# Eight staging tiles for transposed weights, remade plan constants, and feed-forward pieces held behind the last attention step

**Trace summary.** One profiled execution on the slowest core, in us unless ns is written; L12 is line 12 of the kernel. 1 busy time (PEld: TensorE's weight loads), 2 busy tenths in 40 slices (PEclk: granted clock), 3 DMA queues, 4 the chain that ended last, 5 costly groups with the idle time before them and its releaser, 6 DMA issues.

```text
span 2074.7 us, 39016 instructions; the slowest of 8 cores (2039.4 to 2074.7 us)
## 1 busy us (share of the span) xinstructions
PE 1759.4 (85%) x15872; PEld 837.8 (40%) x15872; DVE 825.0 (40%) x1585; ACT 1343.9 (65%) x1402; POOL 230.5 (11%) x334
## 2 busy tenths in 40 slices
PE   1244388898999999989999999999999999998597
PEld 1232343343344444434444444444444444444243
DVE  2444974274336332723235332353221622212532
ACT  2346675436654776558866888769988789887020
POOL 1121200030002000300012000120000300000100
PEclk9655699999999999999999999999999999999799
DMA  9898875366625562555426444365532643321322
GB/s 193 192 204 241 259 189 118 88 138 141 151 52 152 142 148 65 124 133 141 113 67 177 123 126 100 82 172 129 128 85 67 168 118 110 80 70 45 109 85 41
DMA packets 145728, 262.82 MB, mean 127 GB/s; under 512 B 16656, under 2 KB 82192, under 8 KB 145552
## 3 DMA queue, kind: packets, MB, share of 16 engines
q1 hardware_dynamic: 120672, 171.05, 31.8%
q0 software_dynamic: 24880, 89.27, 19.0%
HBM read 202.46 MB, written 57.80 MB: 125 GB/s over the span
## 4 chain that ended last, share of the span: by engine, by line
PE 64%; DMA 12%; ACT 8%; DVE 8%; issue 8%; POOL 0%; SPq 0%; DVEq 0%; POOLq 0%; ACTq 0%
PE ps_f L626 18%; PE ps_av L575 16%; PE ps_s L554 14%; PE ps_f L614 14%; DMA scr_w<-stg 6%; DMA w1c<-scr_w 4%; ACT g L674 3%; ACT PT L661 3%; DVE stat L712 2%; DMA scr_v<-xn 1%; ACT L661 1%; ACT L674 1%; DVE y_win L743 1%; PE ps_f L600 1%; DVE hst L820 1%
## 5 line engine op out<-in xcount | busy, mean ns | idle before, releaser
L661 ACT ACTIVATE PT<-ps_s 128x1024 bf16<-128x1024 f32 (+3 forms) x1152 | 1052.0, 951 | 504.7 <-PE ps_s L554 502.7
L575 PE MATMUL ps_av<-vt,PT 128*128 128x65 bf16 x8448 | 470.3, 198 | 112.2 <-DVE PT L737 58.4
L614 PE MATMUL ps_f<-xn2f,w1c 128*128 128x512 bf16 x2048 | 506.9, 387 | 29.5 <-DMA w1c<-scr_w 25.7
L626 PE MATMUL ps_f<-w2r,g 128*128 128x512 bf16 x2048 | 503.1, 380 | 0.2 <-DVE o L829 0.2
L575 PEld LDWEIGHTS ps_av<-vt,PT 128*128 128x128 bf16 x8448 | 329.9, 99 | 366.3 <-issue 248.3
L820 DVE TENSOR_SCALAR hst<-ps_f,stat 128x512 f32<-128x512 f32 x256 | 207.0, 809 | 510.3 <-PE ps_f L614 441.9
L554 PE MATMUL ps_s<-kq,kt 64*128 64x512 bf16 x1792 | 356.1, 394 | 22.8 <-ACT PT L661 21.3
L614 PEld LDWEIGHTS ps_f<-xn2f,w1c 128*128 128x128 bf16 x2048 | 183.0, 99 | 214.6 <-issue 43.7
L626 PEld LDWEIGHTS ps_f<-w2r,g 128*128 128x128 bf16 x2048 | 177.0, 98 | 157.0 <-issue 1.1
L554 PEld LDWEIGHTS ps_s<-kq,kt 64*128 64x128 bf16 x1792 | 86.1, 93 | 267.8 <-issue 151.8
L829 DVE TENSOR_TENSOR o<-ps_f,b2b 128x512 f32<-128x512 f32 x64 | 44.2, 691 | 324.2 <-PE ps_f L626 324.2
(11 more groups left out here) (52 smaller groups left out, 901.4 us busy)
## 6 DMA issues: line engine op xcount, KB each, us to landing
w1c<-scr_w SPq DMA_DIRECT2D x256, 256.0 KB, 2.9
vt<-scr_v SPq DMA_DIRECT2D x288, 130.0 KB, 2.6
xr<-x_in POOLq DMA_DIRECT2D x60, 512.0 KB, 8.2
kt<-scr_k SPq DMA_DIRECT2D x224, 128.0 KB, 2.8
w1raw<-w_in SPq DMA_DIRECT2D x32, 512.0 KB, 9.8
w2raw<-w_in SPq DMA_DIRECT2D x32, 512.0 KB, 6.9
out<-xr POOLq DMA_DIRECT2D x32, 512.0 KB, 4.0
out<-o POOLq DMA_DIRECT2D x32, 512.0 KB, 6.1
```

The source lines that it names most:

```text
L575: mm = pe.matmul(ps_av[:, h, 66 * qb:66 * qb + 65], PT[s % 3][:, h, P * qb:P * (qb + 1)], vt[n % NB][:, kc % 4, 65 * h:65 * h + 65], start ...
L614: mm = pe.matmul(ps_f[b], w1c[chunk % 4][:, c, :], xn2f[w % 2][:, c, :], start=(c == 0), stop=(c == 7))
L626: mm = pe.matmul(ps_f[b], g[:, k, P * t:P * (t + 1)], w2r[:, k, 512 * dh:512 * (dh + 1)], start=(k == 0), stop=(k == 31))
L661: act.activation(PT[s % 3][:, :, c0:512], ps_s[s % 2][:, :, c0:512], AF.Exp, bias=-SHIFT, scale=0.125)._wait_ge(s_sc, s + 1).then_inc(s_ex ...
```

**Starting point.**

- time, median of 2 runs: 2072.43 us (2067.77 to 2077.09)
- profiled execution: its own time, span of its slowest core: 2076.23 us, 2074.7 us
- busy on that core: TensorE, ScalarE, VectorE: 1759.4, 1343.9, 825.0 us
- second-layer matmuls (L626), busy of 2048: 503.1 us
- first-layer matmuls (L614), busy of 2048: 506.9 us
- mean DMA rate over the span: 127 GB/s

**Computes.**

```python
def attn(x):                       # x: [8, 4096, 1024], 16 heads of 64, q = k = v = x
    w = einsum('bhqd,bhkd->bhqk', q, k) / sqrt(64)
    w = softmax(where(causal, w, min))
    return einsum('bhqk,bhkd->bhqd', w, v)

def ffn(x, w1, b1, w2, b2):        # w1: [4096, 1024], w2: [1024, 4096]
    bw1 = mean(abs(w1), axis=1) * sign(w1)
    h = gelu(einsum('bsd,hd->bsh', x, bw1) + b1)
    bw2 = mean(abs(w2), axis=1) * sign(w2)
    return einsum('bsh,dh->bsd', h, bw2) + b2

x = x + layernorm(attn(layernorm(x)))
x = x + layernorm(ffn(layernorm(x), w1, b1, w2, b2))
```

**Modification.**

`STAGE[7]` goes from 0 to 60; it enters `late`, which now spreads window 6's pieces up to 60 steps past the last attention step. Staging for turned w1 tiles grows from two tiles to eight: the four `w1c` tiles, which are otherwise filled only after all stores, and four slices of `xn2f[1]`, which window 1 fills first; the plan gets a rule that window 1's tiles are turned only after the 32nd weight tile. The waits move with the buffers. Five durations of the model change: a vector operation costs 0.08 us less, sign work on ScalarE 0.92 or 1.95 us, an exponential 0.1 + 0.82 us, a weight load 2.6 us, and the limit on ScalarE's backlog for sign work is 2.2 us (it was 1.2).

```diff
-STAGE = (20, 20, 22, 22, 24, 24, 26, 0)
-LOAD_AT, LOAD, AHEAD = 12.0, 2.2, 0.6
+STAGE = (20, 20, 22, 22, 24, 24, 26, 60)
+LOAD_AT, LOAD, AHEAD, GATE = 12.0, 2.6, 0.6, 2.2
...
-        dve = max(dve, at) + cost
+        dve = max(dve, at) + cost - 0.08
...
+            if kind == "st" and w == 1 and turned < 32:
+                continue
...
-            if (... LOAD_AT + LOAD * (i + 1) <= pe and act <= pe + 1.2
+            if (... LOAD_AT + LOAD * (i + 1) <= pe and act <= pe + GATE
...
-                act = max(act, pe) + (2.25 if i % 2 else 1.05)
+                act = max(act, pe) + (1.95 if i % 2 else 0.92)
...
-        act += 0.17 + 0.853 * (512 - c0) / 512
+        act += 0.1 + 0.82 * (512 - c0) / 512
...
-    stg1 = [at(f"stg1_{i}", [P, 8, P], BF16, 2048 * i) for i in range(2)]
+    stg1 = w1c + [xn2f[1][:, 2 * i:2 * i + 2, :].rearrange("p a (b q) -> p (a b) q", q=P) for i in range(4)]
...
-    s_w1st = [sem(f"s_w1st{i}") for i in range(2)]
+    s_w1st = [sem(f"s_w1st{i}") for i in range(8)]
...                                   # ScalarE, first gelu
-                    if w == 0 and b == 0:
-                        for i in range(2):
-                            act.wait_ge(s_w1st[i], 16 * 16)
...                                   # VectorE, "t2"
+                    if w == 1 and t == 0:
+                        for i in range(4, 8):
+                            dve.wait_ge(s_w1st[i], 16 * 4)
...                                   # VectorE, "w1b"
-                    if hc >= 2:
-                        dve.wait_ge(s_w1st[hc % 2], 16 * (hc // 2))
-                    dve.tensor_copy(stg1[hc % 2].rearrange("p c q -> p (c q)"), ps_fb[b]
+                    if hc >= 8:
+                        dve.wait_ge(s_w1st[hc % 8], 16 * (hc // 8))
+                    dve.tensor_copy(stg1[hc % 8].rearrange("p c q -> p (c q)"), ps_fb[b]
...                                   # GpSimd, "w1b"
-                    pool.dma_start(out=scr_w1[hc], in_=stg1[hc % 2]).then_inc(s_w1st[hc % 2], 16)
+                    pool.dma_start(out=scr_w1[hc], in_=stg1[hc % 8]).then_inc(s_w1st[hc % 8], 16)
...                                   # SyncE, after the last "w1b"
-                    for i in range(2):
-                        sp.wait_ge(s_w1st[i], 16 * 16)
+                    for i in range(8):
+                        sp.wait_ge(s_w1st[i], 16 * 4)
                     for n in range(4):
                         load_w1c(n)
```

More of the change, by code:

```diff
@@ L196, in try_prep @@
         if i < 64:
-            if (turned >= i - (1 if i < 32 else 3) and LOAD_AT + LOAD * (i + 1) <= pe and act <= pe + 1.2
+            if (turned >= i - (1 if i < 32 else 3) and LOAD_AT + LOAD * (i + 1) <= pe and act <= pe + GATE
                     and (i % 2 or dve <= pe + 1.2)):
                 order.append(("w1a", i) if i < 32 else ("w2a", (i - 32) // 4, i % 4))
-                act = max(act, pe) + (2.25 if i % 2 else 1.05)
+                act = max(act, pe) + (1.95 if i % 2 else 0.92)
                 sign_done[i] = act + 0.1
```

**Outcome.** Change in run time: -1.1%.

The changed kernel took 2049.7 us (median of 11 runs) against 2069.93 us (10 runs) for the kernel before: a ratio of 0.9893, 95% interval 0.9869 to 0.9917, about 22 us. On a second chip, where the kernel before took 2087.09 us, the same kernel had a ratio of 0.9941 (0.9912 to 0.9970). The gain is about 1% on the first chip and 0.6% on the second, and at most half of the 45 us that was forecast. Ratios, and the three times at the very end of this text, leave disturbed runs out; other medians take all runs.

A forecast was written before the change was run, and what follows sets the result against it. TensorE was taken as bound by its own work except at the start and the last handover, so time taken out there comes off the end: 2072 - 25 - 20 = 2027 us, range 1992 to 2062.

The forecast's parts named there:

- 25 us at the start: Start, weights turned and stored: eight staging tiles nearly end the waits for stores; 25 us won, bounded near 38 us.
- 20 us at the handover: Handover to the last window's feed-forward: 27 us of pieces moved behind the last attention step, about 20 us won.
- VectorE's 91.8 us: First 260 us: VectorE's waits for stores of the two staging tiles, which should nearly vanish with eight tiles.
- The forecast's cap: Start: four slices of 207 us at 208 GB/s would take 169 us at 255, bounding the gain near 38 us.
- The plan holds 27 of 128 pieces behind the last attention step.: End: STAGE's new last entry makes the plan hold 27 of window 6's 128 pieces there, 27 us in all.
- They leave a stretch where TensorE is the limit.: Last window's attention: the held pieces, 27 us in all, come out of a stretch that TensorE limits.
- the 0.98 us of busy time taken from the page: Length of a piece, four second-layer matmuls, from the page's 503.1 us over 2048 matmuls.
- And enter one where it waits.: Handover: the pieces enter a stretch where TensorE waits 26.8 us for normalised tiles.
- the 8 us that were taken for extra work of VectorE: Handover: VectorE, which makes the normalised tiles, gets some 8 us of extra evictions and statistics.

**Why the prediction was half right.**

It forecast 2027 us, 45 us under the 2072 it started from, in two terms: 25 us at the start, where the weights are loaded, turned on TensorE and stored, and 20 us at the handover from the last window's attention to its feed-forward. The measured gain is 22 us (ratio 0.9893, interval 0.9869 to 0.9917) and 12 us on a second chip (0.9941). The time lay within its range; the size did not, and the largest certain part of the gain was in neither term.

**The main cause of the outcome.** The remade order of work made the last three windows shorter, by 9 us on the first chip (836.7 to 827.4) and by 7 us on a third chip, where the new order on the two old staging tiles took 827.5 us and the old order on eight tiles 834.6. Of the 20 us at the end only 2.6 came: the last window's attention went from 302.1 to 299.8 us and the part behind it from 161.7 to 161.4. What is left for the start and windows 2 to 4 is, by subtraction, 13 us on the first chip and 3 on the second (estimates: 22 and 12 less 9).

**The start: waits for stores vanish, DMA bytes cap what that is worth.** The wait vanished as forecast, VectorE's 91.8 us became none, and the bytes are the limit behind it, but 25 us was too much. With the eight tiles alone, on the third chip, TensorE's turning of w1 waited 71.2 us for signs (the sign tiles that ScalarE makes from raw w1), the chain of work that ended last went 37.8% through loads of raw w1 tiles where it had gone 39.2% through stores, and the ratio was 0.9963 (0.9914 to 1.0012). On that same chip, with the new order, two staging tiles ended window 1 at 394.5 us and eight at 392.6, although VectorE waited 78.6 us for stores in the first and never in the second. A run with 8.4 MB of useless loads beside the weights moved 45.90 MB on core 0 in the first 200 us, against 45.22 without them on the same chip, and ended window 1 34.1 us later: there the bytes bind. The forecast's cap took 255 GB/s for the whole start. Before, the cores moved 205 to 221 GB/s over the first 200 us; with the change they moved 226 to 239 on the first chip and 215 to 226 on the second. At core 0's 226 the 41.50 MB of before take 184 us, 16 us less than 200 (an estimate), not 38. The Trainium skill says under "Perfetto Trace Analysis", "Identifying the Most-Contended Engine", that the occupancy of the DMA engines is misleading and that the rate should be judged instead. The trace agrees: a share of 0.97 went with 205 GB/s and one of 1.00 with 255, so it was the run with more bytes, not the share, that settled it.

**"The plan holds 27 of 128 pieces behind the last attention step."** A piece is four matmuls of the feed-forward, and window 6's pieces are what can fill the handover. This is the step that failed first. It was worked out from `late`, the function that the last entry of STAGE enters. But `late` only says when a piece must come; the loop of `plan` also places one wherever its model finds TensorE with nothing to do, and that model gives TensorE 0.66 us a step and ScalarE 0.92, so it finds such places all the time. 4 pieces stayed (16 matmuls in the trace), and a last entry of 80, 100 or 200 does not make it more.

**"They leave a stretch where TensorE is the limit."** This failed too, and it would have cost most of the 20 us even with the right count. TensorE was 96% busy there (241.19 of 250 us, from 1600 to 1850 us), but ScalarE stood right behind it: 0.28 us of slack in each 2.21 us, a pair of attention steps with one piece in it. Without its piece such a pair takes 1.86 us on ScalarE, so 23 pieces taken from such pairs free some 8 us at most (an estimate). With 27 pieces truly held, and some left in place behind the gelus, the last window's attention fell by 2.5 us, the rest grew by 2.6, and the kernel stood level with the change on the same chip (0.9947 and 0.9941). ScalarE's short gaps fell by 12 us there and its gaps of over 0.5 us rose by 9, for a cause that is not shown. Without the pieces behind the gelus the attention grew by 10.1 us, since TensorE then waited 22.3 us for ScalarE. Besides, a piece between two steps costs 0.86 us from start to start (gaps of 1.538 us with it, 0.675 without), not the 0.98 us of busy time taken from the page.

**"And enter one where it waits."** Right. With 23 pieces more in the handover, TensorE's wait for normalised tiles fell from 23.0 to 6.3 us and the part behind attention grew by only about 3 us, so the 8 us that were taken for extra work of VectorE there were too much. The free room was there; the pieces could not be had for it cheaply.

**What the forecast left out.** Most of the 9 us in windows 5 to 7 were in no term. TensorE's idle time there for the causal masks fell from 8.9 to 4.0 us and for the normalisation from 11.0 to 9.1, its wait for ScalarE rose from 11.5 to 15.0, and its busy time fell from 802.7 to 797.3 us (medians of the cores), of which the 4 pieces are about 3.5. Which of the changed durations does it was not tried; the last entry of STAGE cannot, except in the last window, where it first enters. It is also open why window 1 ended at 381.7 us on the first chip and at 392.6 to 394.5 on the two others, with the same tiles and the same order; the kernel before was traced on the first alone.

The Trainium skill's "Perfetto Trace Analysis", section "Optimization Strategy", advises interleaving stretches that different engines bind. The runs agree with a limit: the attention of the last window already was such a mix, and taking pieces out of it for the handover gave back 2.5 us for 19.8 us of pieces (23 of 0.86).

**What to carry to other kernels.**

Before moving work off a nearly full engine, read the slack of the engine behind it in the same period: here 0.28 us of ScalarE in 2.21 us, so a piece of 0.86 us taken out of the period is worth 0.28 to 0.35 us at best; measured, 23 of them were worth 2.5 us. Where a static order comes out of a small planner, count the events in the order it prints, not in the rule that is meant to shape it (4, not 27). And when a wait for stores is to vanish, ask what the same DMA engines carry: with a wait of 78.6 us for stores and without it, window 1 ended 2 us apart on one chip, and TensorE's turning waited for the loads instead.

**What the runs showed of the hardware that was not expected.**

Once the waits for stores were gone, the rate of the DMA engines at the start did not respond to demand: 226 GB/s on core 0 over 200 us without and 230 GB/s with 8.4 MB more asked for, after 207 GB/s before. The median landing of a 512 KB w1 load on that core was 10.1 us before, 10.2 us with the new order on two staging tiles, 15.7 us with eight tiles alone, 13.7 us with the change, and 16.4 us with the extra loads. Where the stores no longer waited for each other, each load took longer.

ScalarE switching from exponential to gelu and back is a hole of 6.3 us for the attention (1.28 + 3.71 + 1.28 us), in which TensorE lives on pieces alone; leaving them out cost up to 6.0 us a time.

Chips differ about as much as this change does: the kernel before took 2069.9, 2087.1 and 2083.6 us on three of them, while the last window's attention took the same 299.8 us with the change's order on all three. Windows 5 to 7 took 827.4 to 828.0 us there; what differs lies before them.
